# Graph layer: 452 turns in the edge stage, four feature buffers in the first stage, bf16 zeros in the k/v pass

**Trace summary.** One profiled execution on the slowest core, in us unless ns is written; L12 is line 12 of the kernel. 1 busy time (PEld: TensorE's weight loads), 2 busy tenths in 40 slices (PEclk: granted clock), 3 DMA queues, 4 the chain that ended last, 5 costly groups with the idle time before them and its releaser, 6 DMA issues. The chain is left out here.

```text
span 4143.1 us, 80550 instructions
## 1 busy us (share of the span) xinstructions
PE 3708.1 (90%) x22880; PEld 1837.2 (44%) x22880; DVE 2688.2 (65%) x5490; ACT 2310.2 (56%) x6061; POOL 1922.8 (46%) x1875
## 2 busy tenths in 40 slices
PE   4478878887999999999999999999799999999999
PEld 3334432232343434343434444434355666666666
DVE  7368663333898989898999998989663333333333
ACT  4434435553577777787777777777633333333332
POOL 3178855554767677677676777777200000000000
PEclk8699889998799999999999999999869999999999
DMA  6644545555777777777777777777330000000000
GB/s 187 163 140 137 158 137 186 185 190 158 220 216 225 223 218 224 216 225 218 224 219 223 220 225 223 228 214 226 108 114 6 9 7 3 9 9 0 9 9 9
DMA packets 374970, 612.78 MB, mean 148 GB/s; under 512 B 83727, under 2 KB 245902, under 8 KB 374333
## 3 DMA queue, kind: packets, MB, share of 16 engines
q1 hardware_dynamic: 273294, 337.67, 25.9%
q0 software_dynamic: 94176, 259.39, 23.4%
q10 hardware_dynamic: 7104, 11.01, 0.8%
HBM read 513.90 MB, written 93.84 MB: 147 GB/s over the span
## 5 line engine op out<-in xcount | busy, mean ns | idle before, releaser
L1603 POOL DMA_INDIRECT s_rows<-scratch_src_rows,s_idx_w x1404 | 1357.5, 967 | 589.3 <-issue 452.4
L1811 DVE SCALAR_TENSOR_TENSOR s_enc<-s_enc,s_a_dst,s_ps_d 128x512 f32<-128x512 f32 x912 | 638.4, 741 | 105.4 <-PE s_ps_d L1630 96.6
L2259 DVE SCALAR_TENSOR_TENSOR kx_y_all<-e_ps_o,kx_gate,kx_y_all 128x256 f32 (+1 forms) x392 | 173.5, 480 | 685.0 <-PE e_ps_o L2314 685.0
L1894 DVE TENSOR_TENSOR s_rows<-s_rows,s_ps_x 128x1024 f32<-128x1024 f32 x456 | 550.6, 1207 | 22.2 <-ACT s_a_w L1739 21.9
L1708 ACT ACTIVATE s_enc<-s_ps_f 128x1024 f32<-128x1024 f32 x456 | 464.4, 1018 | 162.9 <-PE s_ps_f L1615 149.3
L1666 PE MATMUL s_ps_a<-s_rows,s_hot_e 128*64 128x264 f32 x3648 | 538.4, 419 | 1.9 <-DVE s_rows L1894 1.7
L1753 ACT ACTIVATE s_hot_e<-k_iota_row,s_rel_w 128x64 f32<-128x64 f32 x1824 | 484.6, 338 | 0.0
L2273 ACT ACTIVATE ke_sums<-e_ps,kx_b,kx_g 128x448 f32<-128x448 f32 x224 | 162.2, 724 | 513.5 <-PE e_ps L2293 513.5
L1662 PE MATMUL s_ps_a<-ke_sums,k_ident 128*128 x798 | 292.1, 449 | 106.1 <-DVE ke_sums L1887 64.3
L2293 PE MATMUL e_ps<-kx_xT,ke_sums 128*128 (+1 forms) x896 | 348.7, 542 | 6.2 <-PEq L180 6.2
L2314 PE MATMUL e_ps_o<-ke_sums 128*128 128x256 f32 x1568 | 347.6, 379 | 0.0
(11 more groups left out here) (279 smaller groups left out, 5138.7 us busy)
## 6 DMA issues: line engine op xcount, KB each, us to landing
s_table<-scratch_dst_parts SPq DMA_DIRECT2D x912, 96.0 KB
s_relb<-scratch_rel_rows SPq DMA_DIRECT2D x228, 256.0 KB
s_rows<-scratch_pre_rows SPq DMA_DIRECT2D x105, 528.0 KB
scratch_pre_rows<-m_rows SPq DMA_DIRECT2D x57, 528.0 KB
scratch_pre_rows<-n_rows SPq DMA_DIRECT2D x48, 528.0 KB
s_rows<-scratch_src_rows,s_idx_w POOLq DMA_INDIRECT x1404
s_feat<-scratch_step_parts SPq DMA_DIRECT2D x228, 54.0 KB
s_pen_w<-scratch_pen_rows SPq DMA_DIRECT2D x228, 48.1 KB
```

What stands on the lines that cost most here:

```text
L1603: pool.indirect_dma_start(out=rows[:, d % R, m, :], out_offset=None, in_=scr["src_table"], in_offset=bass.IndirectOffsetOnAxis(ap=idx_w[:, ...
L1811: V.scalar_tensor_tensor(out=enc[:, d % 2, c, :], in0=enc[:, d % 2, c, :], scalar=a_dst[:, c:c + 1], in1=ps_d[:, c, :], op0=ALU.add, op1=A ...
L1894: V.tensor_tensor(v, v, by.unsqueeze(3).to_broadcast([P, TD, H, HD]), ALU.mult).then_inc(weighed, 1)
```

**Old kernel.**

| what | value |
|---|---|
| time, median of 3 runs | 4132.12 us (4130.77 to 4160.59) |
| profiled execution | 4144.86 us, its span 4143.1 us |
| mean granted TensorE clock | 0.938 |
| busy, share of the span | PE 90%, PEld 44%, DVE 65%, ACT 56%, POOL 46% |
| HBM | 147 GB/s over the span |

**Task.**

```python
# N = 6250 nodes, 206250 edges sorted by dst, H = 8 heads of D = 32
h = (x @ W.T).reshape(n, H, D)
h_src, h_dst = h[src], h[dst]
alpha = jnp.einsum('ehd,hd->eh', h_src, a_src) + jnp.einsum('ehd,hd->eh', h_dst, a_dst)
enc = jax.nn.relu(edge_attr @ edge_W.T + edge_b).reshape(-1, H, D)
alpha = alpha + jnp.sum(enc * h_dst, axis=-1)
alpha = jnp.where(alpha >= 0, alpha, 0.2 * alpha)
ex = jnp.exp(alpha - jax.ops.segment_max(alpha, dst, num_segments=n)[dst])
denom = jax.ops.segment_sum(ex, dst, num_segments=n)
attn = ex / jnp.maximum(denom[dst], 1e-10)
out = jax.ops.segment_sum(h_src * attn[..., None], dst, num_segments=n)
...
# mix: kv and kv_mod are sums over all nodes of products of keys and values
kv_mod = jnp.einsum('bhni,bhnj,bhne->bhije', kn, kn, vN)
kv = jnp.einsum('bhnd,bhne->bhde', kn, vN)
```

**Patch.** A turn holds two steps, and 903 steps need 452 turns; `D` was half of the padded 912 steps and is now 452, while the tables keep 912 steps (57 windows, the last with four turns). Turns gathered ahead become 104 instead of 105. In the first stage the ring of gathered features has four blocks instead of two; a gather waits for the third part of the block four earlier, and its place in GpSimd's program moves, together with those of some stores. Two row buffers now lie inside `edge_idx`, which VectorE writes only once they have been stored. The zeros of the k/v pass are bf16.

```diff
-    R, RT, RP, LAG = 6, 3, 8, 5
+    R, RT, RP, LAG, FR = 6, 3, 8, 5, 4
...
-        jrow_i = s.sb("jrow_i", [1, S], I32)
-        trow_i = s.sb("trow_i", [1, S], I32)
...
+        jrow_i = edge_idx[:].rearrange("p q b t -> p (q b t)")[0:1, 0:S]
+        trow_i = edge_idx[:].rearrange("p q b t -> p (q b t)")[0:1, S:2 * S]
...
-        feats = s.sb("feats", [P, 2, FX])
+        feats = s.sb("feats", [P, FR, FX])
...
                 def features(b):
-                    wait(pool, f_split[2], b - 1)
-                    pool.indirect_dma_start(out=feats[0:SP, b % 2, :], ...).then_inc(f_in[b % 2], 16)
+                    wait(pool, f_split[2], b - FR + 1)
+                    pool.indirect_dma_start(out=feats[0:SP, b % FR, :], ...).then_inc(f_in[b % FR], 16)
...
                 for b in range(2):
                     features(b)
                 pool.wait_ge(rows_made, 2)
...
+                for b in range(2, FR):
+                    features(b)
                 for b in range(SB):
                     pool.wait_ge(rel_made, b + 1)
                     pool.indirect_dma_start(out=got[0:SP, b, 0:GE], ...)
                 keep_parts(0)
-                features(2)
+                features(4)
...
                 keep_parts(1)
-                features(3)
+                features(5)
                 pool.wait_ge(chain_made, 1)
                 pool.dma_start(scr["chain"]...)
-                keep_parts(2)
-                features(4)
                 pool.wait_ge(bf_made, 2)
                 pool.dma_start(scr["rel_rows"]...)
-                keep_parts(3)
-                features(5)
-                pool.dma_start(scr["pen_rows"]...)
+                keep_parts(2)
+                features(6)
                 pool.wait_ge(rel_put, SB)
                 pool.dma_start(scr["edge_rel"], ...)
+                keep_parts(3)
+                features(7)
+                pool.dma_start(scr["pen_rows"]...)
                 keep_parts(4)
-                features(6)
                 keep_parts(5)
-                features(7)
-                keep_parts(6)
                 pool.wait_ge(idx_put, SB)
                 pool.dma_start(scr["edge_idx"], ...)
+                keep_parts(6)
                 keep_parts(7)
...
                 def places(b):
+                    if b == 0:
+                        dve.wait_ge(turns_out, 32)
...
-        zeros = s.sb("zeros", [P, 512])
+        zeros = s.sb("zeros", [P, 512], BF16)
...
-    S = T + NJ - 1
-    S += (-S) % (2 * KW)
+    D = -(-(T + NJ - 1) // 4) * 2
+    S = 2 * D + (-2 * D) % (2 * KW)
-    D = S // 2
-    return dict(..., NW=D // KW, ...)
+    return dict(..., NW=S // (2 * KW), ...)
...
                 def add_src(w):
-                    pe.wait_ge(awin_made, KW * (w + 1))
+                    pe.wait_ge(awin_made, min(D, KW * (w + 1)))
```

More of the change, by code:

```diff
@@ L300, in stage_start @@
         flags_made = s.sem("flags_made")
+        turns_out = s.sem("turns_out")
         flags_out = s.sem("flags_out")
@@ L306, in stage_start @@
         idx_put = s.sem("idx_put")
-        f_in = s.sem2("f_in")
+        f_in = s.sem2("f_in", FR)
         f_left = s.sem2("f_left")
@@ L393, in features @@
                 def features(b):
-                    wait(pool, f_split[2], b - 1)
-                    pool.indirect_dma_start(out=feats[0:SP, b % 2, :], out_offset=None, in_=ins["edge_f"], in_offset=at(b)).then_inc(f_in[b % 2], 16)
+                    wait(pool, f_split[2], b - FR + 1)
+                    pool.indirect_dma_start(out=feats[0:SP, b % FR, :], out_offset=None, in_=ins["edge_f"], in_offset=at(b)).then_inc(f_in[b % FR], 16)
                 def keep_parts(b):
@@ L406, in _ @@
                 pool.wait_ge(rows_made, 2)
-                pool.dma_start(scr["turns"][:, 0:KS].unsqueeze(0), trow_i[:].rearrange("p (w k) -> p w k", k=KS)).then_inc(stored, 16)
-                pool.dma_start(scr["turns"][:, KS:2 * KS].unsqueeze(0), jrow_i[:].rearrange("p (w k) -> p w k", k=KS)).then_inc(stored, 16)
+                pool.dma_start(scr["turns"][:, 0:KS].unsqueeze(0), trow_i.rearrange("p (w k) -> p w k", k=KS)).then_inc(turns_out, 16)
+                pool.dma_start(scr["turns"][:, KS:2 * KS].unsqueeze(0), jrow_i.rearrange("p (w k) -> p w k", k=KS)).then_inc(turns_out, 16)
+                for b in range(2, FR):
+                    features(b)
                 for b in range(SB):
@@ L418, in _ @@
                 keep_parts(1)
-                features(3)
+                features(5)
                 pool.wait_ge(chain_made, 1)
                 pool.dma_start(scr["chain"].rearrange("w a k -> w (a k)"), chain[:].rearrange("w a k -> w (a k)")).then_inc(stored, 16)
-                keep_parts(2)
-                features(4)
                 pool.wait_ge(bf_made, 2)
                 pool.dma_start(scr["rel_rows"].rearrange("(p b) e -> p b e", p=SP), rel_b[0:SP]).then_inc(stored, 16)
-                keep_parts(3)
-                features(5)
-                pool.dma_start(scr["pen_rows"].rearrange("(p b) e -> p b e", p=SP), pens[0:SP]).then_inc(stored, 16)
+                keep_parts(2)
+                features(6)
                 pool.wait_ge(rel_put, SB)
                 pool.dma_start(scr["edge_rel"], edge_rel[:].rearrange("p q b t -> p (q b t)")).then_inc(stored, 16)
+                keep_parts(3)
+                features(7)
+                pool.dma_start(scr["pen_rows"].rearrange("(p b) e -> p b e", p=SP), pens[0:SP]).then_inc(stored, 16)
                 keep_parts(4)
-                features(6)
                 keep_parts(5)
-                features(7)
-                keep_parts(6)
                 pool.wait_ge(idx_put, SB)
                 pool.dma_start(scr["edge_idx"], edge_idx[:].rearrange("p q b t -> p (q b t)")).then_inc(stored, 16)
+                keep_parts(6)
                 keep_parts(7)
@@ L440, in _ @@
                     pool.wait_ge(f_stored[u], 32)
-                pool.wait_ge(stored, 16 * 7)
+                pool.wait_ge(stored, 16 * 5)
             @block.tensor
@@ L523, in split @@
                     else:
-                        act.wait_ge(f_in[b % 2], 16 * (b // 2 + 1))
+                        act.wait_ge(f_in[b % FR], 16 * (b // FR + 1))
                         wait(act, f_stored[b % 4], 16 * (b // 4))
-                    A.copy(f_parts[0:SP, b % 4, part * EF:(part + 1) * EF, :], feats[0:SP, b % 2].rearrange("p (f e) -> p f e", e=GE)).then_inc(f_split[part], 1)
+                    A.copy(f_parts[0:SP, b % 4, part * EF:(part + 1) * EF, :], feats[0:SP, b % FR].rearrange("p (f e) -> p f e", e=GE)).then_inc(f_split[part], 1)
                 put(0)
@@ L638, in rows_of_steps @@
                     link(V.tensor_tensor(trow, steps[0:1, :], jrow, ALU.subtract))
-                    V.tensor_scalar(trow_i[:], trow, float(T - 1), None, ALU.min).then_inc(rows_made, 1)
-                    V.tensor_scalar(jrow_i[:], jrow, float(NJ - 1), None, ALU.min).then_inc(rows_made, 1)
+                    V.tensor_scalar(trow_i, trow, float(T - 1), None, ALU.min).then_inc(rows_made, 1)
+                    V.tensor_scalar(jrow_i, jrow, float(NJ - 1), None, ALU.min).then_inc(rows_made, 1)
                 def scales():
@@ L710, in remainder @@
                     dve.wait_ge(f_split[part], b + 1)
-                    x = feats[0:SP, b % 2].rearrange("p (f e) -> p f e", e=GE)
+                    x = feats[0:SP, b % FR].rearrange("p (f e) -> p f e", e=GE)
                     V.tensor_tensor(x, x, f_parts[0:SP, b % 4, part * EF:(part + 1) * EF, :], ALU.subtract).then_inc(f_left[part], 1)
@@ L1310, in plan_dims @@
     T = -(-E // GE)
-    S = T + NJ - 1
-    S += (-S) % (2 * KW)
+    D = -(-(T + NJ - 1) // 4) * 2
+    S = 2 * D + (-2 * D) % (2 * KW)
     assert NT % 2 == 1 and NT % 7 == 0 and E < T * GE and S <= 1024 and S % 8 == 0 and NJ <= P
-    D = S // 2
-    return dict(N=N, E=E, NT=NT, NJ=NJ, T=T, S=S, D=D, NW=D // KW, NP=D * PRE_TURNS // PRE_OF, NA=D * PRE_TURNS // PRE_OF * KV_TURNS // KV_OF)
+    return dict(N=N, E=E, NT=NT, NJ=NJ, T=T, S=S, D=D, NW=S // (2 * KW), NP=D * PRE_TURNS // PRE_OF, NA=D * PRE_TURNS // PRE_OF * KV_TURNS // KV_OF)
 def pre_before(dims, d):
```

**Outcome.** The kernel now needs 1.3% less time.

The kernel after takes 4096.38 us (median of 4, 4093.79 to 4107.52), the kernel before on the same chip 4142.97 us (4 runs). The ratio is 0.9866, 95% interval 0.9822 to 0.9910: 1.3% faster, where 55 us less and 4077 us had been forecast. The profiled execution took 4095.85 us, its span 4093.8 us, 49.3 us less than the span before.

A forecast was written before the change was run, and what follows sets the result against it. The prediction took the stages of a single-core program to follow one another, each priced by its own stage: 17 + 35 + 3 = 55 us, 4132 − 55 = 4077 us, with a range of 4056 to 4106 us.

The forecast's parts named there:

- The edge stage: Edge loop: four turns fewer at 4.22 us each take out about 17 us, with nothing expected back.
- The first stage: Tile loop: ScalarE's six waits for gathered features, 51.3 us, go; about a third is given back, 35 us gained.
- The forecast's ten tiles: First stage: with four feature buffers a gather is issued ten tiles earlier, so ScalarE's six waits should go.
- the bound on the store queue: First stage: three stores per tile at about 0.61 us, about 90 us for 49 tiles, below the loop's 115 us.
- The clearing: k/v pass: three float32 clearing matmuls hold TensorE from 216.7 to 221.0 us; in bf16 about 3 us go.

**Why the prediction was right, and which term was too large.**

**Outcome.** The change made the kernel 46.6 us faster (4142.97 to 4096.38 us, ratio 0.9866, interval 0.9822 to 0.9910). The forecast was 55 us and 4077 us, with a range of 4056 to 4106 us: direction and range held. The 4077 us were counted from 4132 us, the median of three runs of the kernel before; a fourth moved it to 4143. Part of the closeness is luck: of the 49.3 us between the two profiled executions some 6 us come from the k/v pass with its clock, which the forecast did not have; without them it is 43 us against 55. The main cause is the ring of four feature buffers in the first stage, with the order of GpSimd's gathers and stores that goes with it. With the ring alone the kernel took 4112.86 us, 26 us less than the kernel before beside it, and the k/v pass could start at 188.1 us in place of 216.7. The next part is the four turns, about 14 us.

**The edge stage: right, a little less by the end.** The forecast priced four turns at the loop's pace of 4.22 us, 17 us, and expected nothing back. In all profiled executions, first to last encoding took 1920.1 to 1922.4 us with 456 turns (three kernels) and 1900.6 to 1907.0 us with 452 (five kernels): means of 1921.2 and 1903.2, 18 us apart. Up to the start of the experts it is 2097.4 to 2105.0 us against 2085.0 to 2089.4, 14 us by the means. Whether something is given back after the last encoding is not shown: that stretch took 177.1 to 184.0 us with 456 turns and 178.9 to 185.0 with 452. With the turns alone the time showed a ratio of 0.9975 (0.9937 to 1.0013), too wide to show 14 us by itself.

**The first stage: right mechanism, mis-sized term.** The forecast said that six waits of ScalarE for gathered features, 51.3 us, would go, and that about a third would come back as later stores, so that 35 us are gained. The waits went to nothing, but half came back: ScalarE's waits for the stores of parts rose from 22.3 to 48.3 us and the gain was 26.3 us. (The forecast's ten tiles are the lead of a gather over its use; against the kernel before it is issued eight tiles earlier.)

The mis-sized term is the bound on the store queue. The forecast took it as 49 tiles times three issues at the median of 0.61 us, 90 us, below the 115 us of a loop without the waits. The median hides the long issues: in the trace of the kernel before, the same 147 issues already took 125.7 us, 29 of them over 1.2 us, 23 of these beside a 513 KB store of GpSimd. So the queue, and not the loop, was the next limit, and the trace at hand showed it. In the kernel after, 27 of the 147 took over 1.2 us, up to 3.1 us, and all 27 ran while a 513 KB store of GpSimd was in flight; of the 120 shorter ones 46 met one of GpSimd's large stores. With its few small stores the queue was issuing for 137.8 of 150.3 us.

Three variants of the kernel after were measured. Without the bulk stores (all but one row of each 513 KB store of features left out) the issues took 105.3 us, the k/v pass started at 162.9 us, 27.5 us earlier than in the kernel after, and the kernel took 4071.88 us (0.9794 of the kernel before beside it). With the row stores issued by ScalarE the pass started at 179.0 us, though the issues left to SP grew longer. A deeper ring of parts, eleven tiles for eight, halved ScalarE's wait to 23.6 us and changed nothing: the pass started at 189.9 us against 190.4. So bulk stores made up 32.5 us of the queue's time and the number of issues most of the rest. Why an issue gets longer beside a bulk store stays open; the DMA engines were busy for 0.69 of the time from 40 to 185 us, not full in the mean. The feature ring took away one wait for DMAs, and the nearly full store queue behind it kept half of the price.

That stores of GpSimd and of SP meet each other agrees with the Trainium skill, "DMA: Bandwidth & Descriptors", section "Issuing engines are not separate DMA queues", which says that DMAs started by scalar, sync or gpsimd run on the same 16 engines and interleave. It calls the time to initiate a DMA usually small relative to the DMA itself. For a single store of parts the trace agrees, 0.61 us to issue and 2.9 us from issue to landing in the median; summed over 163 issues it still filled 137.8 of 150.3 us.

**The clearing: right.** The forecast was 3 us. TensorE is held for 1.1 us in place of 4.3. The bf16 zeros alone make no difference in the time that can be measured (ratio 1.0010, 0.9979 to 1.0040).

**What the forecast did not have: the k/v pass.** It got 9.5 us shorter in the profiled executions, of which the clearing explains 3. The rest goes with the granted clock of TensorE, which differs from execution to execution in code that the change leaves alone. Before, the clock fell from 1.00 in the middle of the pass; after, it stayed until 505 us. These are 40 us stretches before and after (busy us of PE, PEld, DVE, ACT, POOL, then granted clock, DMA share, GB/s):

```profile
345.00:385.00 40.00, 32.75 (x353) 16.35 (x351) 33.07 (x45) 19.90 (x84) 33.60 (x22) 1.00 0.46 147
385.00:425.00 40.00, 34.44 (x303) 16.76 (x303) 30.23 (x45) 17.27 (x72) 33.51 (x22) 0.91 0.47 144
425.00:465.00 40.00, 33.55 (x291) 16.03 (x292) 30.25 (x41) 16.69 (x70) 33.38 (x22) 0.84 0.47 145
```
```profile
345.00:385.00 40.00, 33.22 (x351) 16.56 (x352) 33.09 (x46) 19.64 (x84) 33.91 (x21) 1.00 0.44 134
385.00:425.00 40.00, 32.77 (x353) 16.37 (x352) 33.09 (x49) 19.84 (x84) 33.70 (x21) 1.00 0.44 142
425.00:465.00 40.00, 32.78 (x351) 16.34 (x349) 33.08 (x48) 18.97 (x80) 33.99 (x20) 1.00 0.44 137
```

At 1.00 the engine runs at the upper of its two levels, 2.4 GHz; a mean of 0.91 or 0.84 mixes in stretches at the lower one, 1.2 GHz. The clock fell in five of eight profiled executions and stayed in three: the kernel after, the one with eleven tiles of parts and the one without bulk stores. The kernel after with only the row stores moved to ScalarE lost it again (0.83 at 345 to 385 us). The pass, from the clearing to the mix, took 379.8 to 386.0 us where the clock stayed and 389.3 to 405.5 where it fell; among the five with bf16 zeros it took 390.8 and 394.9 in the two where it fell. What makes it fall stays open: in the stretch before the fall TensorE was busy for 32.75 of 40 us, about as in the same stretch of the kernel after. Nor is it shown that the change moves the odds. The clock also widens every comparison: 31 runs of the kernel before went from 4115.46 us at a mean granted clock of 0.950 to 4170.43 us at 0.934.

**What to carry to other kernels.**

When a change takes away a wait, look up how full the next thing in the loop is by its own spans in that stage, all of them summed, and not by the median of one times the count: 125.7 us against 90 here, in the trace that the forecast was made from. A wait names the buffer where a limit is felt: a deeper buffer that halves the wait and moves no end shows that the limit lies elsewhere, here in the queue that issues the stores, by their number and by the bulk stores beside it. Price a stage that the change leaves alone with its spread from execution to execution, and judge small parts by the stage's own starts in the trace.

**What the runs showed of the hardware that was not expected.**

The issue of a DMA on the SP queue is not of fixed length. For a store of parts it took 0.60 us at the least and up to 3.1 us in the kernel after, where every issue of a tile store over 1.2 us ran beside a 513 KB store of GpSimd. With these stores cut to one row 5 long issues were left in place of 27, up to 2.1 us.

The k/v pass has two paths of nearly equal length. With the clock at 1.00 TensorE's last sum starts at 539.9 us in the kernel after, but GpSimd's last gather of source rows only at 558.6:

```profile
L928 PE MATMUL n_ps_r<-n_kp x784: 192/195/262, 209.9 to 539.9; 128*32 128x33 f32 x196
```
```profile
L1064 POOL DMA_INDIRECT n_rows<-scratch_src_rows,n_idx x192: 946/2032/2892, 194.8 to 558.6; - x192
```

Before, with the lower clock, TensorE was the later of the two:

```profile
L925 PE MATMUL n_ps_r<-n_kp x784: 192/196/262, 238.3 to 594.5; 128*32 128x33 f32 x196
```
```profile
L1061 POOL DMA_INDIRECT n_rows<-scratch_src_rows,n_idx x192: 946/954/2477, 220.9 to 572.3; - x192
```

In all eight profiled executions the mix begins 11.4 to 11.8 us after the later of the two: after the gathers in the three where the clock stayed, after TensorE's sum in the other five.

A gather has two lengths here, and the two medians only tell which group is the larger. In the kernel after, 98 of the 192 start inside one of VectorE's products of 2.1 us, which read two inputs from SBUF; these take 1.96 to 2.89 us and end 0.81 to 0.83 us after the product does. The other 94 start inside none and take 0.95 to 1.03 us. The other seven profiled executions show the same two groups without an exception (86 to 98 long ones). Some of them in the kernel after (start, duration):

```profile
438.02 2.15 DVE L1007 TENSOR_TENSOR n_kp<-n_kp 128x1920 f32<-128x1920 f32 x1
438.88 2.11 POOL L1064 DMA_INDIRECT n_rows<-scratch_src_rows,n_idx  x1 [0.30 <-issue]
...
443.76 0.95 POOL L1064 DMA_INDIRECT n_rows<-scratch_src_rows,n_idx  x1 [0.30 <-issue]
444.43 2.15 DVE L1007 TENSOR_TENSOR n_kp<-n_kp 128x1920 f32<-128x1920 f32 x1
```

The Trainium skill, "SBUF — State Buffer", section "Who interferes with whom", says that an instruction of VectorE with two SBUF inputs contends with one of GpSimd that reads SBUF. These gathers read their indices from SBUF (`n_idx`), and the trace agrees: 0.95 us outside the products, 1.96 us and more when started inside one.
